# The second activation quantisation moved from GpSimd to VectorE

**Trace summary.** One profiled execution on the slowest core, in us unless ns is written; L12 is line 12 of the kernel. 1 busy time (PEld: TensorE's weight loads), 2 busy tenths in 40 slices (PEclk: granted clock), 3 DMA queues, 4 the chain that ended last, 5 costly groups with the idle time before them and its releaser, 6 DMA issues.

```text
span 2530.3 us, 34804 instructions; the slowest of 8 cores (2513.2 to 2530.3 us)
## 1 busy us (share of the span) xinstructions
PE 1301.7 (51%) x12248; PEld 911.7 (36%) x12248; DVE 1078.0 (43%) x1835; ACT 554.4 (22%) x874; POOL 1017.5 (40%) x431
## 2 busy tenths in 40 slices
PE   0012222222224665766667576666666666766786
PEld 0001111111113453544445444444444444544453
DVE  3565555444445333444343344434344433434421
ACT  0002222222213222322222232222222222222210
POOL 0000000222212555444555544455554445555465
PEclk9999999999998888788888888788888878887888
DMA  4864332111110000000000000000000000000000
GB/s 149 257 217 132 125 128 89 59 58 58 56 36 18 9 26 18 26 17 18 18 18 26 18 26 18 17 18 19 25 18 26 18 18 17 26 18 18 10 9 25
DMA packets 33904, 120.21 MB, mean 48 GB/s; under 512 B 4996, under 2 KB 4996, under 8 KB 33732
## 3 DMA queue, kind: packets, MB, share of 16 engines
q1 hardware_dynamic: 16740, 56.11, 7.2%
q0 software_dynamic: 10656, 38.80, 4.2%
q10 hardware_dynamic: 6336, 23.07, 3.1%
HBM read 101.19 MB, written 16.78 MB: 47 GB/s over the span
## 4 chain that ended last, share of the span: by engine, by line
POOLq 36%; DVE 27%; DMA 9%; issue 9%; ACT 8%; PE 7%; DVEq 2%; ACTq 1%; POOL 0%; SPq 0%
POOLq L237 19%; POOLq L233 12%; DVE hred L646 9%; DMA vs<-w 5%; POOLq L207 2%; POOLq L217 2%; DVE xn L603 2%; DMA h_sb<-w 2%; DVE TLblk L619 2%; DVE vs L582 2%; ACT L351 2%; PE pmisc L796 1%; DVE x L523 1%; PE pT L786 1%; ACT xnfm L365 1%
## 5 line engine op out<-in xcount | busy, mean ns | idle before, releaser
L232 POOL TENSOR_TENSOR xn<-h_sb,sc2bc 128x1024 f32<-128x1024 f32 x128 | 300.4, 2347 | 714.0 <-ACTq L375 690.4
L824 PE MATMUL pout<-t2T,k 128*128 128x512 bf16 x2048 | 518.8, 417 | 8.8 <-POOLq L237 8.8
L234 POOL TENSOR_SCALAR k<-xn,TLblk 128x1024 bf16<-128x1024 f32 x128 | 483.7, 3779 | 26.4 <-issue 26.4
L766 PE MATMUL pm1a<-k1fm,t1T 128*128 128x128 bf16 x4096 | 299.3, 241 | 234.8 <-ACTq L330 234.8
L766 PEld LDWEIGHTS pm1a<-k1fm,t1T 128*128 128x128 bf16 x4096 | 279.2, 110 | 242.8 <-issue 239.8
L824 PEld LDWEIGHTS pout<-t2T,k 128*128 128x128 bf16 x2048 | 211.8, 106 | 293.8 <-issue 105.1
L766 PE MATMUL pm1b<-k1fm,t1T 128*128 128x128 bf16 x4096 | 264.4, 226 | 1.4 <-ACTq L330 1.2
L215 POOL TENSOR_TENSOR xn<-xb 128x1024 f32<-128x1024 f32 x64 | 130.1, 2033 | 304.6 <-DMA xb<-xh 216.5
L766 PEld LDWEIGHTS pm1b<-k1fm,t1T 128*128 128x128 bf16 x4096 | 248.2, 102 | 4.0 <-issue 2.2
L639 DVE TENSOR_SCALAR u_s<-pmisc,P64blk 64x128 f32<-64x128 f32 x64 | 22.0, 343 | 518.0 <-PE pmisc L796 518.0
L646 DVE TENSOR_REDUCE hred<-h_sb 128x128 f32<-128x4096 f32 x32 | 224.1, 7002 | 41.6 <-ACTq L330 36.0
(11 more groups left out here) (154 smaller groups left out, 1455.7 us busy)
## 6 DMA issues: line engine op xcount, KB each, us to landing
vs<-w ACTq DMA_DIRECT2D x44, 512.0 KB, 4.8
h_sb<-w SPq DMA_DIRECT2D x42, 512.0 KB, 4.5
xb<-xh SPq DMA_DIRECT2D x32, 512.0 KB, 3.4
xb<-xo SPq DMA_DIRECT2D x32, 512.0 KB, 3.5
out<-out_s POOLq DMA_DIRECT2D x32, 512.0 KB, 3.0
h_sb<-w POOLq DMA_DIRECT2D x21, 512.0 KB, 5.1
out_s<-w POOLq DMA_DIRECT2D x21, 512.0 KB, 5.0
xn<-win SPq DMA_DIRECT2D x1, 256.0 KB
```

The costliest lines, as they stand in the source:

```text
L232: g.tensor_tensor(sj, hs, bcb, ALU.mult)
L234: g.tensor_scalar(k2[:, q * 1024:(q + 1) * 1024], scr_sq[:], TL["C_t"][:, 0:1], TL["nC_t"][:, 0:1], op0=ALU.add, op1=ALU.add)
L766: ti = t.matmul(reg, t1T[:, k * 4096 + m * 128:k * 4096 + (m + 1) * 128], k1fm[oi % 2][:, k * 128:(k + 1) * 128], start=(k == 0), stop=(k ...
L824: ti = t.matmul(pout[:, d * 512:(d + 1) * 512], k2[:, hk * 128:(hk + 1) * 128], t2T[:, hk * 1024 + d * 512:hk * 1024 + d * 512 + 512], sta ...
```

**Timings so far.**

- time, median of 2 runs: 2534.1 us (2533.35 to 2534.86)
- the profiled execution: time, span of its slowest core: 2531.98 us, 2530.3 us
- busy: TensorE: 1301.7 us (51%)
- busy: VectorE: 1078.0 us (43%)
- busy: GpSimd: 1017.5 us (40%)
- busy: ScalarE: 554.4 us (22%)
- chain that ended last, GpSimd lines 233 and 237 (`k2`): 12% and 19% of the span
- chain that ended last, VectorE line 646 (maximum): 9% of the span

**Computes.**

```python
h_t = h_(t-1) * Abar + (ln(x) @ W_in.T)_t * Bbar        # scan over the sequence, 64 states
x = x + (h * C_param) @ W_out.T
s = 127 / max(max|ln(x)|, 1e-5)                         # one scale per token
k = gelu((round(ln(x) * s) / s) @ wq(w1).T)             # 4096 hidden
s = 127 / max(max|k|, 1e-5)
out = x + (round(k * s) / s) @ wq(w2).T
```

**Patch.**

`k2` is made by VectorE, right after the scale of the same chunk and before VectorE's work for the next iteration. Its scratch is the first half of `vs2` instead of `scr_sq`. The semaphore counts chunks instead of quarters: the first GELU of the next chunk and `mm2` wait for the whole of `k2`. Each quarter still waits for the `mm2` of the chunk before to have read the same quarter.

```diff
--- before.py
+++ after.py
@@ -135,7 +135,7 @@
             "sq1a", "sq2a", "r1d", "r2d", "sqr1q", "sqr1a", "xn_", "xnT", "xnfm_", "umm", "scan",
             "hb", "wout", "x2_", "sqr2q", "sqr2a", "uev",
             "k1s_", "k1T", "k1fm_", "mm1", "gelu", "hmax", "hmaxT", "sc2_",
-            "rowT", "rowe", "bcmm", "bce", "k2q", "m2h", "outv", "od", "pTe"]
+            "rowT", "rowe", "bcmm", "bce", "k2_", "m2h", "outv", "od", "pTe"]
 
     with ExitStack() as ctx:
         S = {n: ctx.enter_context(nc.semaphore(n)) for n in SEMS}
@@ -216,30 +216,9 @@
                                 ALU.mult)
                 g.drain().then_inc(S["sq1a"], 1)
 
-            def gp_k2(oi):
-                for q in range(4):
-                    if q == 0:
-                        g.wait_ge(S["bce"], oi + 1)
-                        g.wait_ge(S["k1s_"], min(oi + 3, NCH))
-                        g.wait_ge(S["r1d"], min(oi + NCH + 4, NIT))
-                        g.wait_ge(S["r2d"], min(oi + 3, NCH))
-                    if oi >= 1:
-                        g.wait_ge(S["m2h"], 4 * (oi - 1) + q + 1)
-                    hs = h_sb[:, q * 1024:(q + 1) * 1024].rearrange(
-                        "p (m t) -> p m t", m=8)
-                    sj = scr_sq.rearrange("p (m t) -> p m t", m=8)
-                    bcb = sc2bc.unsqueeze(1).broadcast_to([128, 8, 128])
-                    g.tensor_tensor(sj, hs, bcb, ALU.mult)
-                    g.drain()
-                    g.tensor_scalar(k2[:, q * 1024:(q + 1) * 1024], scr_sq[:],
-                                    TL["C_t"][:, 0:1], TL["nC_t"][:, 0:1],
-                                    op0=ALU.add, op1=ALU.add)
-                    g.drain().then_inc(S["k2q"], 1)
-
             gp_sq1(0)
             gp_sq1(1)
             for b in range(NIT + 3):
-                oi1 = b - NCH - 1
                 oi3 = b - NCH - 3
                 if NCH <= b + 1 < NIT:
                     gp_sq2(b + 1)
@@ -250,8 +229,6 @@
                     g.wait_ge(S["outv"], oi3 + 1)
                     g.dma_start(out=dr["out"][oi3 * 128:(oi3 + 1) * 128, :],
                                 in_=out_s[oi3 % 2][:]).then_inc(S["od"], 16)
-                if 0 <= oi1 < NCH:
-                    gp_k2(oi1)
             g.wait_ge(S["od"], 16 * NCH)
 
         @block.scalar
@@ -318,10 +295,8 @@
 
             def se_gelu(oi, g):
                 s.wait_ge(S["mm1"], 8 * oi + g + 1)
-                if oi >= 1:
-                    s.wait_ge(S["k2q"], 4 * (oi - 1) + g // 2 + 1)
-                    if g == 0:
-                        s.wait_ge(S["hmax"], oi)
+                if g == 0 and oi >= 1:
+                    s.wait_ge(S["k2_"], oi)
                 if oi == 0 and g == 2:
                     s.wait_ge(S["q1"], NWT)
                 bank = pm1a if g % 2 == 0 else pm1b
@@ -658,6 +633,20 @@
                 v.tensor_single_scalar(a2d[:], TL["cl2"][:],
                                        TL["s2o"][:, 0:1], ALU.mult)
                 D_().then_inc(S["sc2_"], 1)
+                v.wait_ge(S["bce"], oi + 1)
+                for q in range(4):
+                    if oi >= 1:
+                        v.wait_ge(S["m2h"], 4 * (oi - 1) + q + 1)
+                    hs = h_sb[:, q * 1024:(q + 1) * 1024].rearrange(
+                        "p (m t) -> p m t", m=8)
+                    vq = vs2[:, 0:1024].rearrange("p (m t) -> p m t", m=8)
+                    bcb = sc2bc.unsqueeze(1).broadcast_to([128, 8, 128])
+                    v.tensor_tensor(vq, hs, bcb, ALU.mult); D_()
+                    v.tensor_scalar(k2[:, q * 1024:(q + 1) * 1024],
+                                    vs2[:, 0:1024],
+                                    TL["C_t"][:, 0:1], TL["nC_t"][:, 0:1],
+                                    op0=ALU.add, op1=ALU.add); D_()
+                D_().then_inc(S["k2_"], 1)
 
             ve_fa1a(0)
             ve_fa1b(0)
@@ -812,13 +801,11 @@
 
             def te_mm2(oi, tiles):
                 if tiles[0] == 0:
-                    t.wait_ge(S["k2q"], 4 * oi + 2)
+                    t.wait_ge(S["k2_"], oi + 1)
                     if oi == 0:
                         t.wait_ge(S["q1e"], NWT)
                     if oi >= 1:
                         t.wait_ge(S["outv"], oi)
-                else:
-                    t.wait_ge(S["k2q"], 4 * oi + 4)
                 for hk in tiles:
                     for d in range(2):
                         ti = t.matmul(
```

**After the run.** Faster: a run takes 9.9% less time than it did.

The changed kernel takes 2282.14 us (median of 9 runs, 2277.87 to 2319.35), the one before 2532.4 us (median of 8). The ratio is 0.901 with an interval of 0.900 to 0.9021: about 250 us less. The longest of the nine runs had one die at a granted clock of 0.87 against 0.91 and is left out of the ratio.

A forecast was written before the change was run, and what follows sets the result against it. The prediction took the feed-forward stage's closed 55.3 us chain, with k2 on GpSimd, as the bound. Saving 7.7 us over 31 iterations gives 239, plus 5 for the last chunks: 2534 - 244 = 2290 us, range 2245 to 2375.

The forecast's parts named there:

- 7.7 us saved in each iteration: Feed-forward stage: ScalarE's sum of the square of x2 at 20.6 instead of 28.3 us, so 47.6 instead of 55.3 an iteration.
- the closed chain: Feed-forward stage: scale, k2, squares, ScalarE's sums, normalisation, maximum, scale; 55.3 us, 26.4 of it k2 on GpSimd.
- ScalarE's order: Feed-forward stage: the sum follows the GELU of group 3, at 20.6 us, though the square is ready near 18.5.
- The second half of `mm2`: TensorE: reads the last quarter's buffer until 8.9 us after the start, so k2 ends at about 11.3.
- `k2` on VectorE: Scaling and two-scalar passes on VectorE: with drains about 2.4 us a quarter, 9.6 in all, ending at about 11.3.
- The 5 us for the end: Last chunks: 5 us added to the 239 us over 31 iterations, because their k2 no longer takes 26 us.
- The estimate of 1.2 to 1.36 us for the multiply: VectorE's k2 multiply of 1,024 elements, from 0.68 us measured for 512 elements.
- 0.81 us for the two-scalar pass: VectorE's k2 pass of 1,024 elements, taken from a measured pass of that size.
- The way to the other side: TensorE's clock: slowed mm1 cancels the gain; mm2 slowed too gives 59 us an iteration, 2,660 us; slower 0.03.
- The rival: TensorE: all mm1 groups at 3.57 us, GELU 3 ending 7 us later and the gain vanishing; slower 0.03.

**Why the prediction was right, and by how much it was off.**

**What was claimed.** The forecast was 2290 us, 244 us less, from 7.7 us saved in each iteration of the feed-forward stage; 2282.1 us were measured, and 8.1 us an iteration (46.9 instead of 55.0).

**The main cause.** The gain comes from taking GpSimd's quantisation out of the closed chain that links one iteration to the next. Before, GpSimd needed 26.4 us for the four quarters of `k2`, and only behind them in its in-order queue came the squares of `x2` and `x`, which ScalarE must sum before the square roots, the normalisation, the next GELUs and the next maximum. With GpSimd doing the same work, but the squares put between the quarters, the kernel took 2371.8 us; with the quarters in place but in the old order it took 2526.1 us. So 154 us, 63% of the 244 us from that control to the changed kernel, are the queue's order. The other 90 us come with the move to VectorE once the order is mended: on GpSimd quarter 2 still held back the square of `x`, in the iterations shown by 3.8 us (it began 24.7 us after `k2`'s start instead of 20.9). On average over the steady iterations the sum of the square of `x2` begins at 20.7 us in both kernels and the maximum at 38.2 us with the reordered GpSimd against 35.5, which is the whole difference between iterations of 49.7 and 46.9 us. The forecast had this mechanism and did not split it. The split says what each step gave in this sequence, and not what each would give alone: a `k2` made as short as now but left ahead of the squares was not tried. By the timeline it would hardly hold them either, since `x2` is ready only 14.9 us after `k2`'s start and `k2` is then done.

**The bound that took over was named.** The forecast said that the sum of the square of `x2` would next be held by ScalarE's order, behind GELU 3, at 20.6 us, and not by the square, ready near 18.5 us. Measured in two successive iterations of the changed kernel: the square is ready at 16.8 us in the first, GELU 3 ends at 19.4 and 20.2 us. Over all steady iterations the sum begins 20.7 us after `k2`'s start instead of 28.5, which is 7.8 of the 8.1 us. From there to the start of the maximum the chain is as long as before, 15.10 against 15.16 us (1536.17 to 1551.27, and 1727.30 to 1742.46 before).

**The terms that were slightly mis-sized, and some luck.** The second half of `mm2` was taken to end 8.9 us after the start, from one iteration of the kernel before. In the iteration shown of the changed kernel it ended at 7.8 us and in the next at 8.6, at mean granted clocks of 0.86 and 0.79 against 0.74 in the one that the forecast read. That one was late for its kernel. The transposes behind `mm2` began there at 8.7 us, on average before the change at 8.1 (7.1 to 9.0), and on average after it at 8.6 (7.6 to 9.2): the row at hand happened to stand near what the changed kernel does. `k2` on VectorE took 2.25 us a quarter, not 2.4, and ended at 11.0 us on average where 11.3 was forecast; nothing hung on that, since VectorE's next task, the evacuation of `u`, then waited 0.47 us for TensorE and `mm1`'s first group was not ready. The 5 us for the end, on top of the saving of the last iterations, were a little too many: the last two intervals and the part behind the last maximum gave 16.1 us together, where 2 x 7.7 + 5 = 20.4 had been counted.

**The price of VectorE.** The estimate of 1.2 to 1.36 us for the multiply met 1.225 us, and 0.81 us for the two-scalar pass 0.812. The Trainium skill, "GPSIMD Engine Reference", section 3.1, gives a two-input float32 add of 2,048 elements as 1.96 times slower on GpSimd; here the multiply of 1,024 is 2.347 / 1.225 = 1.92 times slower, so this case agrees. The same page, section 4.1, calls GpSimd roughly line-rate for one input. This case differs: the pass, with one input and two added scalars, took 3.779 us there and 0.812 us on VectorE, 4.7 times as long, and the measurement decides. 4 x (3.779 - 0.812) = 11.9 us an iteration of `k2`'s shortening come from that pass and 4 x (2.347 - 1.225) = 4.5 us from the multiply.

**The way to the other side did not come.** The rival was a TensorE at half clock, with the groups of `mm1` at 3.57 us. In the iteration shown of the changed kernel `mm1` ran at a granted clock of 1.00 from 1526.9 to 1543.4 us, and the idle gaps between `mm2` and the end of `mm1` were at most 1.54 us. The whole kernel's granted clock rose from 0.88 and 0.85 (the medians of the two dies) to 0.91, but this was not a second source of gain. The slow groups of before cost nothing: behind the sum of the square of `x2` the way to the maximum was as long with them (15.16 us) as without (15.10). The second half of `mm2`, which now is on the chain, was on average no faster than before. And the die at 0.848 was not slower than the one at 0.879 (2520.5 and 2522.5 us). What can make the change lose is rather its other half. With whole chunks handed over while GpSimd still made `k2`, the kernel took 2716.0 us, 182 us more than before. On VectorE the timeline shows no wait for it: `k2` ends 2.3 us before the first group of `mm1` does.

**What the forecast left unsaid.** VectorE is busy 59% of the span, which looks like room. But `k2` ended just 0.5 us ahead of VectorE's next task (copying the scan's input `u` out of PSUM), in the iteration shown and on average. With the multiply done twice, 5.2 us more work an iteration, the kernel took 2424.2 us, 142 us or 4.5 us an iteration more: after the move there is hardly any slack left at this place. Some 2.9 us of it is VectorE's late start on that next task; about 1.3 us more came from TensorE, which then waited 2.93 us in the middle of its work and ran its next groups at a lower granted clock (0.58 and 0.80).

**What to carry to other kernels.**

An engine that is busy 40% of the time can set the period of a pipeline if a long job of its in-order queue stands ahead of short ones on which the next iteration depends: read the chain of one closed iteration, and see what stands in front of the short job. Either move the long job or put the short ones between its parts; here the reordering alone brought 63% of the gain without touching another engine. And price the handing over with the move: nothing was seen to wait for the same coarse semaphore behind a `k2` of 10 to 11 us, and it cost 182 us behind one of 26 us.

**What the runs showed of the hardware beyond what was expected.**

TensorE's clock fell behind a pause of 2.93 us. In the kernel with the doubled multiply the granted clock was still 1.00 during the pause (1551.4 to 1554.4 us, TensorE busy 0.07 us), then 0.58 for 3.1 us from 1555.3 on, which is the lower level of 1.2 GHz for most of them, then 0.80 for 2 us and 1.00 again from 1560.4 us. The first group of 32 matmuls behind the pause took 3.21 us instead of 1.95. In the changed kernel the gaps of TensorE stayed under 1.6 us in the same stretch, and its groups of `mm1` took 1.95 us. Why the clock fell after this pause was not tried further.

GpSimd and VectorE are not independent of each other. In the changed kernel a VectorE instruction on a single column (line 549) took 1.70 us at 1537.69:

```profile
1537.48 1.89 POOL L215 TENSOR_TENSOR xn<-xb 128x1024 f32<-128x1024 f32 x1 [4.17 <-ACTq L313]
1537.69 1.70 DVE L549 SCALAR_TENSOR_TENSOR TLblk<-TLblk 128x1 f32<-128x1 f32 x1
...
1541.44 0.16 DVE L564 SCALAR_TENSOR_TENSOR TLblk<-TLblk 128x1 f32<-128x1 f32 x1
```

It started 0.2 us after GpSimd's square of `x` and ended with it, at 1539.4 us; the same kind of instruction took 0.16 us with GpSimd idle. In the kernel before it took 1.70 us in the same place, so it is no part of the gain. In the other direction the effect was small: GpSimd's multiply took 2.33 to 2.37 us in all 128 cases of the kernel before and its two-scalar pass 3.78; with the squares put between the quarters, a few passes took 3.94 to 4.00 us, and why was not tried. Writing the multiply over its own input changed nothing (2.349 us in place, 2.347 us through the scratch).
